# Criss-cross attention on 8 images: weights from energies computed a second time, statistics and weights beside the averages, residual added last

## The chip, the cores and the metric

The kernel runs on one core of a Trainium2 chip. The metric is device time in microseconds (us) of one execution. A profile is one execution recorded by the hardware profiler; its times are in us unless marked ns. Engine names: PE is TensorE (PEld its weight loads), ACT is ScalarE, DVE is VectorE, POOL is GpSimd, SP is SyncE, which here only issues DMAs.

## The reference

For each image the output is `gamma * out + x`, where `out` averages the values `v` along the row and along the column of every pixel, with one softmax over both (cut to what matters; 8 images, 512 channels, 96 x 96 pixels, 64 channels for q and k):

```python
q = einsum('nchw,oc->nohw', x, wq) + bq
k = einsum('nchw,oc->nohw', x, wk) + bk
v = einsum('nchw,oc->nohw', x, wv) + bv
e_row = einsum('ncyx,ncyi->niyx', q, k)
e_col = einsum('ncyx,ncix->niyx', q, k)
e_col = where(diag, -1e30, e_col)
attn = softmax(concatenate([e_row, e_col], axis=1), axis=1)
a_row, a_col = attn[:, :96], attn[:, 96:]
out = einsum('niyx,ncyi->ncyx', a_row, v) + einsum('niyx,ncix->ncyx', a_col, v)
return gamma * out + x
```

## The kernel before

All five engines run streams written out by hand and joined by semaphores; an engine takes its instructions strictly in the order of its stream. Inside an image, 24 **blocks** of 4 lines (NB = 24, L = 4, 384 pixels) are the unit of work.

- **Projection** (`project`): a block of x (768 KB, issued on ACT's queue) is scaled, split into two f16 halves (`split_hi` on ACT, `split_lo` on DVE), and multiplied: 12 matmuls of 384 columns for q and k (L805), 36 of 512 columns for v (L813). Values go to DRAM (`store_v`, 256 KB three times a block). Row energies of the block (L824, f32) are made at once, their maximum (L628) and exponentials (L468) taken, and the exponentials stored to DRAM (L268).
- **Weights of an image** (`weights`), a stage of its own after the 24 projection blocks: column energies (L872 adds the masked diagonal, L876 the products, four f32 matmuls for one of 24 parts), from `qk_col`, a copy that POOL turns to column order (L383); maxima, exponentials (kept in `col_exp`) and sums; then a short chain that joins row and column statistics into one factor each; then POOL multiplies the kept column exponentials by the factor (L389), PE transposes them (L894), ACT and DVE cut them into two f16 halves (L528, L743); then the same for the row exponentials, read back from DRAM (L327, L400, L910, L534, L755). L381 to L403 is POOL's part, L866 to L911 PE's.
- **Averages** (`step`): 192 steps an image: for each of 4 channel groups g, 24 column steps, then 24 row steps. A step is 12 f16 matmuls of 96 columns (L847) on one loaded piece of v (192 KB, ring of four slots, L276). A column step is copied to `kept` (even ones by ACT L484, odd by DVE L641). For a row step SP loads the residual piece of x into a ring of four slots `res` (L284), POOL adds `kept` to it (L414), DVE adds the row average (L635), SP stores it (L288).

The order of the work: in a loop over images, `weights(m-1)` runs alone, then the 24 projection blocks of image m, each with the average steps of image m-1 that `slots()` gives it: 12 column steps in each of two blocks, 6 row steps in each of four, for each g. Ahead of the loop, image 0 is projected alone; behind it come the weights and the 192 steps of image 7.

```python
            with pe.Fori(1, N) as m:
                weights(m - 1, True)
                for b, g, row, js in slots():
                    project(m, b, quarters([(m - 1, g, row, j) for j in js]))
            weights(N - 1, False)
```

PE waits before a row step with j of 3 or more until DVE has written the output of step j-3 (L834), and DVE waits for POOL's sum, which waits for the residual.

## Time and profile before

| what | value |
|---|---|
| median of 3 runs | 4958.1 us (4948.25 to 4961.8) |
| the profiled execution | 4959.07 us, span 4956.9 us |
| mean granted TensorE clock | 0.825 |
| busy share of PE, DVE, ACT, POOL | 82%, 52%, 38%, 26% |
| moved by DMA | 971.06 MB, mean 196 GB/s |

A matmul is pipelined and its modelled end is later than the start of the next, so the spacing of matmuls tells PE's pace, not the duration of one. The granted clock is a fraction of 2.4 GHz: 1.00 is 2.4 GHz, 0.50 is 1.2 GHz, and a mean between says that both levels occurred in the stretch. The time is a sum of stages that follow each other, so it is read by stages: with the windows view, which gives each engine's busy time, the clock and the DMA rate in chosen stretches.

### The profile page before, as it was taken

To read this page: it belongs to the slowest core of one execution; us is meant where nothing else is said; L and a number is where in the kernel's file an instruction comes from. 1 tells how busy PE (TensorE), PEld (TensorE's weight loads), DVE (VectorE), ACT (ScalarE), POOL (GpSimd) and SP (SyncE) were. 2 spreads that over 40 slices of the span, in tenths; PEclk is the share of its full clock that TensorE was granted. 3 is DMA by queue.
4 is the path that set the end of the run, shared out by engine and by line. 5 is a ranking of instruction groups with operands and counts; after the bars stand their busy time and mean duration, and the time that the engine had idled before them with its cause. 6 is when DMAs were issued, how large, how long until landed. Compare 5 with 4: busy or idle time off the path is not lost.

```text
span 4956.9 us, 102476 instructions
## 1 busy us (share of the span) xinstructions
PE 4080.3 (82%) x33838; PEld 2622.3 (53%) x33838; DVE 2560.3 (52%) x4190; ACT 1887.3 (38%) x4339; POOL 1264.4 (26%) x1358
## 2 busy tenths in 40 slices
PE   7997888878887888878888788887888878888565
PEld 3555555545555555555555555555555555555454
DVE  4555555645556455555554555555555555556332
ACT  3544334333334333343343433334343343334210
POOL 0013222422224222242112421133122332224323
PEclk9987999679995899959998599976999778996555
DMA  4534888358882678727787178863788548883677
GB/s 121 146 94 129 244 245 249 118 171 243 249 240 88 203 242 248 236 63 239 238 243 226 57 242 244 245 190 93 239 249 243 154 128 243 254 248 99 181 224 227
DMA packets 1064949, 971.06 MB, mean 196 GB/s; under 512 B 68048, under 2 KB 990160, under 8 KB 1064400
## 3 DMA queue, kind: packets, MB, share of 16 engines
q1 hardware_dynamic: 963024, 813.17, 54.8%
q10 hardware_dynamic: 101376, 151.01, 10.3%
q8 instruction: 291, 4.77, 0.4%
q14 instruction: 258, 2.11, 0.1%
HBM read 633.61 MB, written 330.30 MB: 194 GB/s over the span
## 4 chain that ended last, share of the span: by engine, by line
DMA 34%; PE 30%; POOL 9%; issue 9%; DVE 8%; SPq 7%; ACT 3%; DVEq 0%; POOLq 0%; ACTq 0%
DMA out<-res 14%; DMA res<-in_x 12%; PE bank L813 12%; PE bank L847 7%; PE bank L876 6%; POOL res L414 5%; DVE x_amax L596 4%; DMA v_slot<-v_dram 4%; DMA row_st<-row_exp_dram 4%; POOL kept L389 3%; ACT row_st L468 3%; SPq L276 3%; PE bank L872 2%; POOL res L400 2%; SPq L284 1%
## 5 line engine op out<-in xcount | busy, mean ns | idle before, releaser
L414 POOL TENSOR_TENSOR res<-res,kept 128x384 f32<-128x384 f32 x768 | 787.7, 1026 | 2899.9 <-DMA res<-in_x 2899.1
L635 DVE SCALAR_TENSOR_TENSOR res<-bank,u_row,res 128x384 f32<-128x384 f32 x768 | 474.3, 618 | 1250.4 <-POOL res L414 1184.4
L813 PE MATMUL bank<-wv_hi,xh 128*128 128x512 f16 x2304 | 885.5, 384 | 0.0
L813 PE MATMUL bank<-wv_lo,xh 128*128 128x512 f16 x2304 | 882.4, 383 | 0.0
L813 PE MATMUL bank<-wv_hi,xl 128*128 128x512 f16 x2304 | 881.4, 383 | 0.0
L621 DVE SCALAR_TENSOR_TENSOR v_st<-bank,v_st 128x512 f16<-128x512 f32 x576 | 395.6, 687 | 561.3 <-ACT v_st L475 560.2
L468 ACT ACTIVATE row_st<-bank,stats 96x96 f32<-96x96 f32 x768 | 248.8, 330 | 1071.1 <-DVE stats L628 1071.1
L847 PE MATMUL bank<-roww_hi,v_slot 96*128 96x96 f16 x6144 | 546.9, 219 | 104.3 <-DVE res L635 101.9
L475 ACT ACTIVATE v_st<-bank 128x512 f16<-128x512 f32 x576 | 343.3, 596 | 691.3 <-PE bank L813 690.3
L805 PE MATMUL bank<-xh,wqk_hi 128*128 128x384 f16 x768 | 314.6, 410 | 326.8 <-DVE xl L614 326.8
L847 PEld LDWEIGHTS bank<-roww_hi,v_slot 96*128 96x128 f16 x6144 | 464.6, 105 | 159.2 <-DVE res L635 118.9
L847 PE MATMUL bank<-colw_hi,v_slot 96*128 96x96 f16 x6144 | 489.2, 215 | 69.1 <-DMA v_slot<-v_dram 54.8
L484 ACT ACTIVATE kept<-bank,gbv,u_col 128x384 f32<-128x384 f32 x384 | 376.6, 1007 | 399.6 <-PE bank L847 223.0
L847 PEld LDWEIGHTS bank<-colw_hi,v_slot 96*128 96x128 f16 x6144 | 441.5, 103 | 99.0 <-DMA v_slot<-v_dram 30.1
L847 PE MATMUL bank<-roww_lo,v_slot 96*128 96x96 f16 x3072 | 491.4, 219 | 0.0
L847 PE MATMUL bank<-colw_lo,v_slot 96*128 96x96 f16 x3072 | 459.4, 215 | 0.0
L641 DVE TENSOR_SCALAR kept<-bank,u_col,gbv 128x384 f32<-128x384 f32 x384 | 358.4, 933 | 138.4 <-PE bank L847 123.9
L448 ACT ACTIVATE xh<-x_ring,sc_tab 128x1536 f16<-128x1536 f32 x192 | 300.1, 1563 | 264.7 <-DVE sc_tab L610 261.5
L813 PEld LDWEIGHTS bank<-wv_hi,xl 128*128 128x128 f16 x2304 | 226.5, 98 | 280.4 <-issue 12.6
L614 DVE SCALAR_TENSOR_TENSOR xl<-x_ring,sc_tab,xh 128x1536 f16<-128x1536 f32 x192 | 346.3, 1804 | 1.6 <-ACT xh L448 1.6
L813 PEld LDWEIGHTS bank<-wv_lo,xh 128*128 128x128 f16 x2304 | 228.1, 99 | 212.9 <-issue 9.3
L813 PEld LDWEIGHTS bank<-wv_hi,xh 128*128 128x128 f16 x2304 | 227.2, 99 | 214.1 <-issue 10.6
(115 smaller groups left out, 6025.8 us busy)
## 6 DMA issues: line engine op xcount, KB each, us to landing
v_slot<-v_dram SPq DMA_DIRECT2D x1536, 192.0 KB, 3.5
x_ring<-in_x ACTq DMA_DIRECT2D x192, 768.0 KB, 7.0
v_dram<-v_st SPq DMA_DIRECT2D x576, 256.0 KB, 3.6
res<-in_x SPq DMA_DIRECT2D x768, 192.0 KB, 3.8
out<-res SPq DMA_DIRECT2D x768, 192.0 KB, 3.8
row_exp_dram<-row_st SPq DMA_DIRECT2D x192, 144.0 KB, 3.7
row_st<-row_exp_dram SPq DMA_DIRECT2D x192, 144.0 KB, 2.1
x_ring<-in_wvT SPq DMA_DIRECT2D x1, 1024.0 KB, 5.5
```

Source lines behind the costliest of these rows:

```text
L414: pool.tensor_tensor(res[:, j % RR, :], res[:, j % RR, :], kept[:, j * BL:(j + 1) * BL], ALU.add).then_inc(s_radd, 1)
L448: act.activation(xh[:, b % 2, :, :].rearrange("p c n -> p (c n)"), x_ring[:, b % XR, :], ACT.Copy, scale=sc_tab[:, b, 0:1]).then_inc(s_xh, 1)
L468: last = act.activation(row_st[:, b % 2, r * S:(r + 1) * S], er_ps[:, r * S:(r + 1) * S], ACT.Exp, bias=row_nmax[:, at:at + 1], accum_out= ...
L475: act.activation(v_st[:, j, :, 0, :], v_ps[(b * GR + j) % 2].rearrange("p (g c) -> p g c", g=CH), ACT.Copy, scale=1.0 / P_SCALE).then_inc( ...
L484: act.activation(kept_by_col[:, j * L:(j + 1) * L, :], b_ps[j % 3].rearrange("p (l n) -> p l n", l=L), ACT.Identity, scale=u_col[:, 0:1], ...
L614: dve.scalar_tensor_tensor(out=xl[:, b % 2, :, :].rearrange("p c n -> p (c n)"), in0=x_ring[:, b % XR, :], scalar=sc_tab[:, b, 0:1], in1=x ...
L621: dve.scalar_tensor_tensor(out=v_st[:, j, :, 1, :], in0=v_ps[(b * GR + j) % 2].rearrange("p (g c) -> p g c", g=CH), scalar=1.0 / P_SCALE, ...
L635: dve.scalar_tensor_tensor(out=res[:, j % RR, :], in0=b_ps[j % 3], scalar=u_row[:, j:j + 1], in1=res[:, j % RR, :], op0=ALU.mult, op1=ALU. ...
L641: dve.tensor_scalar(kept_by_col[:, j * L:(j + 1) * L, :], b_ps[j % 3].rearrange("p (l n) -> p l n", l=L), u_col[:, 0:1], gbv[:, g:g + 1], ...
L805: last = pe.matmul(qk_ps, w[:, c, :], v[:, b % 2, c, :], start=c == 0 and i == 0, stop=c == CH - 1 and i == 2)
L813: last = pe.matmul(v_ps[(b * GR + j) % 2], v[:, b % 2, c, j * P:(j + 1) * P], w[:, c, :], start=c == 0 and i == 0, stop=c == CH - 1 and i ...
L847: last = pe.matmul(b_ps[j % 3][:, r * S:(r + 1) * S], v[:, r, half, :], a[:, j * L + r, :], start=i == 0, stop=i == 2)
```

## The change

`weights` is gone. Row exponentials are no longer stored or read back, and column exponentials are no longer kept: both are overwritten where they lie in PSUM, and only maxima and sums stay. Five parts take the place of `weights`:

- `col_stats(m)`: column energies for the statistics alone, directly from `qk_all` with a stride (no turned copy of q; POOL copies k with the stride). Beside part i stands column step i of group g = 3 of image m-1.
- `combine(m)`: the chain, now ending in the logarithm of the softmax's denominator (ACT takes Exp, Ln, Exp; two table loads), cut into three bf16 parts; the parts, in both orders, go to DRAM and come back on three partitions of `log_col` and `log_row`. The first 8 row steps of g = 3 stand between.
- `col_weights(m)`: column energies a second time, in the other orientation, with the diagonal and minus the logarithm added by a bf16 matmul (`ones3` by `log_col`); ACT's Exp of that is the weight, which ACT and DVE cut into two f16 halves. The other 16 row steps of g = 3 stand between.
- `row_weights(m-1)`: at the top of the next turn of the loop, the same for rows, beside the 24 column steps of g = 0.
- `slots(k)`: the 24 projection blocks now carry the 120 steps that are left: rows of g = 0, then columns and rows of g = 1 and 2; 8 column steps in each of three blocks, 4 row steps in each of six.

Row steps change too: DVE adds the row average to `kept` in place, and POOL adds the result to the residual last. PE waits for DVE's sum, no longer for the residual. SP stores row step j-2 and loads the residual of j+1 at step j (before: j-1 and j+2).

```diff
+ROW_BLOCKS = 6
+COL_BLOCKS = 3
+STATS_STEPS = 8
...
+def beside(steps, i):
+
+    n = len(steps) - STATS_STEPS
+    return steps[STATS_STEPS + i * n // NB:STATS_STEPS + (i + 1) * n // NB] if steps else []
...
-                    if j > 0:
-                        store_out(k, g, j - 1)
-                    if j + 2 < NB:
-                        load_res(k, g, j + 2)
+                    if j >= 2:
+                        store_out(k, g, j - 2)
+                    if j + 1 < NB:
+                        load_res(k, g, j + 1)
...
@@ gpsimd
+                pool.wait_ge(s_rsum, k * (CH * NB) + (SEED + g * NB + j + 1))
+                pool.tensor_tensor(res[:, j % RR, :], res[:, j % RR, :], kept[:, j * BL:(j + 1) * BL],
+                                   ALU.add).then_inc(s_out, 1)
...
@@ scalar
+            def combine(m):
+                act.wait_ge(s_dve, m * CHAIN + SHIFT_AT)
                 act.activation(row_nmax, row_nmax, ACT.Exp).then_inc(s_fexp, 1)
+                act.activation(col_sum, col_sum, ACT.Exp).then_inc(s_fexp, 1)
+                act.wait_ge(s_dve, m * CHAIN + SUM_AT)
+                act.activation(row_nmax, row_sum, ACT.Ln).then_inc(s_ln, 1)
+                act.wait_ge(s_ln, m + 1)
+                act.activation(col_sum, row_nmax, ACT.Exp, scale=-1.0).then_inc(s_lnexp, 1)
+                for i in range(2):
+                    act.wait_ge(s_cut[i], m + 1)
+                    act.dma_start(log_dram[i, m].rearrange("k a b -> a k b"), log_cut[i][:, :, :]).then_inc(s_lst[i], 16)
+                for i, row in enumerate((log_col, log_row)):
+                    act.wait_ge(s_lst[i], m * 16 + 16)
...
+                    act.dma_start(row, log_dram[i, m].rearrange("k a b -> k (a b)")).then_inc(s_lin[i], 16)
+
+            def col_weights(m):
+                def hi(i):
+                    act.wait_ge(s_cwx, m * NB + (i + 1))
                     act.activation(colw_hi[:, i * L:(i + 1) * L, :], e_ps[i % 4].rearrange("p (l n) -> p l n", l=L),
                                    ACT.Copy, scale=g_col[:, 0:1]).then_inc(s_cwhi, 1)
+
+                act.wait_ge(s_g, m + 1)
+                for i in range(NB):
+                    act.wait_ge(s_cwe, m * NB + (i + 1))
+                    act.activation(e_ps[i % 4], e_ps[i % 4], ACT.Exp).then_inc(s_cwx, 1)
+                    if i > 0:
+                        hi(i - 1)
+                hi(NB - 1)
...
@@ vector
+                    dve.scalar_tensor_tensor(out=kept[:, at], in0=b_ps[j % 3], scalar=u_row[:, j:j + 1],
+                                             in1=kept[:, at], op0=ALU.mult, op1=ALU.add).then_inc(s_rsum, 1)
...
+            def col_weights(m, steps):
+                def column_k(i):
+                    if i < KL:
+                        dve.wait_ge(s_ec, m * NB + NB)
+                    else:
+                        dve.wait_ge(s_cwe, m * NB + (i - KL + 1))
+                    dve.tensor_copy(k_low[i % KL][:, :].rearrange("p (l y) -> p l y", l=L),
+                                    k_by_col[:, i * L:(i + 1) * L, :]).then_inc(s_kw, 1)
+
+                column_k(0)
                 for i in range(NB):
+                    if i + 1 < NB:
+                        column_k(i + 1)
+                    dve.wait_ge(s_cwhi, m * NB + (i + 1))
                     dve.scalar_tensor_tensor(out=colw_lo[:, i * L:(i + 1) * L, :].rearrange("p l n -> p (l n)"),
                                              in0=e_ps[i % 4], scalar=g_col[:, 0:1],
                                              in1=colw_hi[:, i * L:(i + 1) * L, :].rearrange("p l n -> p (l n)"),
                                              op0=ALU.mult, op1=ALU.subtract).then_inc(s_cwlo, 1)
+                    for s in beside(steps, i):
+                        step(*s)
...
@@ tensor
                     if j >= 3:
-                        pe.wait_ge(s_out, k * (CH * NB) + (SEED + g * NB + j - 2))
+                        pe.wait_ge(s_rsum, k * (CH * NB) + (SEED + g * NB + j - 2))
...
+            def col_stats(m, steps):
...
+                    pe.matmul(e_ps[i % 4], ident_bf[:, :], neg_diag[:, :, :].rearrange("p l n -> p (l n)"),
+                              start=True, stop=False)
+                    for r in range(L):
+                        line = slice(r * S, (r + 1) * S)
+                        last = pe.matmul(e_ps[i % 4][:, line], q_by_col[:, i * L + r, :], k_low[i % KL][:, line],
+                                         start=False, stop=r == L - 1)
+                    last.then_inc(s_ec, 1)
+                    if steps:
+                        step(*steps[i])
...
+            def col_weights(m, steps):
+                pe.wait_ge(s_g, m + 1)
+                pe.wait_ge(s_lin[0], m * 16 + 16)
+                for i in range(NB):
+                    if i >= 4:
+                        pe.wait_ge(s_cwlo, m * NB + (i - 3))
+                    pe.wait_ge(s_kw, m * NB + (i + 1))
+                    pe.matmul(e_ps[i % 4], ident_bf[:, :], neg_diag[:, :, :].rearrange("p l n -> p (l n)"),
+                              start=True, stop=False)
+                    pe.matmul(e_ps[i % 4], ones3, log_col[:, i * BL:(i + 1) * BL], start=False, stop=False)
+                    for r in range(L):
+                        line = slice(r * S, (r + 1) * S)
+                        last = pe.matmul(e_ps[i % 4][:, line], k_low[i % KL][:, line], q_by_col[:, i * L + r, :],
+                                         start=False, stop=r == L - 1)
+                    last.then_inc(s_cwe, 1)
+                    for s in beside(steps, i):
+                        step(*s)
...
             with pe.Fori(1, N) as m:
-                weights(m - 1, True)
-                for b, g, row, js in slots():
-                    project(m, b, quarters([(m - 1, g, row, j) for j in js]))
+                row_weights(m - 1, half(m - 1, 0, False), True)
+                for b, steps in slots(m - 1):
+                    project(m, b, quarters(steps))
+                col_stats(m, half(m - 1, CH - 1, False))
+                combine(m, half(m - 1, CH - 1, True))
+                col_weights(m, half(m - 1, CH - 1, True))
```

In `row_weights`, POOL copies k for part i when PE has done the energies of part i-2, and PE's part i is one `ones3` matmul and four f32 matmuls, then column step i; ACT and DVE do as in `col_weights`, DVE without the copy of k. `col_stats(0)`, `combine(0)` and `col_weights(0)` run before the loop without steps, and `row_weights(7)` behind it.

Three places in the order of instructions are spoken of below. The first is DVE's stream where the column weights are made, before: the start of the run of lower halves (L743), each from one PSUM bank; nothing in the run but the next image's block work makes anything that PE's transposes wait for.

```order
L743 SCALAR_TENSOR_TENSOR colw_lo<-bank3,g_col,colw_hi 96x384 [waits colw_hi_ready]
L600 ISA
L601 TENSOR_REDUCE tiny<-bank4 1x1 [waits x_amax_transposed]
L603 TENSOR_SCALAR pow_row<-tiny 1x1 [waits block_max_ready]
L605 TENSOR_SCALAR tiny<-tiny 1x1
L743 SCALAR_TENSOR_TENSOR colw_lo<-bank5,g_col,colw_hi 96x384 [waits colw_hi_ready]
```

The same place now (L796 is the copy of k that PE's next energies wait for, L804 the lower half, L678 a row step of the averages):

```order
L796 COPY k_low0<-qk_all 64x384 [waits col_energy_ready]
L796 COPY k_low1<-qk_all 64x384 [waits col_energy_ready]
L804 SCALAR_TENSOR_TENSOR colw_lo<-bank3,g_col,colw_hi 96x384 [waits colw_hi_ready]
L796 COPY k_low0<-qk_all 64x384 [waits col_weight_energy_ready]
L804 SCALAR_TENSOR_TENSOR colw_lo<-bank0,g_col,colw_hi 96x384 [waits colw_hi_ready]
L676 REGISTER_ALU
L678 SCALAR_TENSOR_TENSOR kept<-bank5,u_row,kept 128x384 [waits average_ready]
```

A copy of k for a later part now stands in DVE's stream behind the lower half of an earlier part. The second place is ACT's stream in the same stage, now (L546 is the Exp, in place in PSUM; L540 the upper half):

```order
L546 ACTIVATE bank3<-bank3 96x384 [waits col_weight_energy_ready,g_ready]
L546 ACTIVATE bank0<-bank0 96x384 [waits col_weight_energy_ready]
L540 ACTIVATE colw_hi<-bank3,g_col 96x384 [waits col_weight_exp_ready]
L546 ACTIVATE bank1<-bank1 96x384 [waits col_weight_energy_ready]
L540 ACTIVATE colw_hi<-bank0,g_col 96x384 [waits col_weight_exp_ready]
```

The upper half of a part (bank3) stands behind the Exp of the next part (bank0). The third place is PE's stream in `col_stats`, now (L956 the diagonal, L960 the f32 energies, L927 the averages):

```order
L956 MATMUL bank0<-neg_diag,ident_bf 96x384 [waits k_column_ready_for_stats,col_sum_ready]
L960 MATMUL bank0<-k_low1,qk_all 96x96 x4
L260 REGISTER_ALU
L927 MATMUL bank7<-colw_hi,v_slot1_50 128x96 [waits v_loaded1,col_average_even_kept]
L927 MATMUL bank7<-colw_lo,v_slot1_50 128x96
L927 MATMUL bank7<-colw_hi,v_slot1_50 128x96 x2
```

Before, the energies of that stage followed each other with nothing between; now the 12 matmuls of a step stand between two of them.

## Rows read from the trace of the kernel before

**Rows 1.** Windows: start:end, length; busy us (count) of PE, PEld, DVE, ACT, POOL; clock; DMA share; GB/s.

```profile
0.00:323.00 323.00, 288.10 (x1518) 147.19 (x1518) 161.56 (x253) 146.16 (x331) 3.98 (x16) 1.00 0.46 131
323.00:441.00 118.00, 87.50 (x423) 64.46 (x424) 72.41 (x147) 51.35 (x167) 58.18 (x70) 0.53 0.19 54
441.00:916.00 475.00, 411.94 (x3807) 254.15 (x3805) 246.29 (x378) 183.90 (x380) 99.50 (x98) 0.93 0.81 242
4623.00:4957.00 334.00, 198.08 (x2304) 173.24 (x2304) 103.40 (x144) 48.03 (x48) 95.26 (x96) 0.53 0.76 225
```

**Rows 2.** Windows inside a weights stage: energies, chain, a piece of the energies.

```profile
323.00:374.00 51.00, 47.36 (x216) 35.50 (x216) 35.22 (x73) 23.80 (x115) 18.30 (x22) 0.54 0.15 46
374.00:382.00 8.00, 1.50 (x6) 0.85 (x7) 5.97 (x21) 0.98 (x3) 0.95 (x2) 0.50 0.33 98
344.00:374.00 30.00, 28.90 (x132) 21.64 (x130) 21.47 (x44) 14.20 (x69) 10.81 (x13) 0.50 0.00 1
```

**Rows 3.** Windows: two blocks with column steps, four with row steps.

```profile
441.00:481.00 40.00, 38.55 (x424) 25.55 (x422) 23.13 (x32) 21.58 (x32) 0.00 (x0) 0.98 0.66 194
481.00:563.00 82.00, 68.09 (x586) 40.55 (x587) 41.46 (x70) 26.64 (x67) 25.04 (x24) 0.94 0.89 274
```

**Rows 4.** The chain that ended last: two projection blocks alone, two parts of energies, a step run.

```profile
288.81 1.67 DVE x_amax L596
...
300.78 1.67 DVE x_amax L596
...
345.29 1.52 PE bank L876 x8
347.30 1.52 PE bank L876 x8
...
4638.99 7.92 PE bank L847 x96
```

**Rows 5.** Windows of 2 us in the last steps, columns as above.

```profile
4720.00:4722.00 2.00, 1.42 (x31) 1.19 (x28) 1.54 (x2) 1.00 (x1) 0.00 (x0) 1.00 0.78 224
...
4888.00:4890.00 2.00, 2.00 (x28) 1.92 (x26) 1.00 (x2) 1.00 (x1) 0.00 (x0) 0.50 0.70 212
```

**Rows 6.** Lines by form: engine, operation, tiles, shapes, count, busy us, mean ns, idle before.

```profile
L484 ACT ACTIVATE kept<-bank,gbv,u_col 128x384 f32<-128x384 f32 x384 | 376.6, 1007 | 399.6 <-PE bank L847 223.0 <-POOL res L414 175.0
L528 ACT ACTIVATE colw_hi<-bank,g_col 96x384 f16<-96x384 f32 x192 | 109.7, 577 | 82.5 <-PE bank L894 77.0
L521 ACT ACTIVATE kept<-kept 96x384 f32<-96x384 f32 x96 | 50.3, 524 | 116.3 <-DVE kept L688 116.3
L743 DVE SCALAR_TENSOR_TENSOR colw_lo<-bank,g_col,colw_hi 96x384 f16<-96x384 f32 x192 | 114.8, 611 | 28.4 <-ACT colw_hi L528 26.7
L635 DVE SCALAR_TENSOR_TENSOR res<-bank,u_row,res 128x384 f32<-128x384 f32 x768 | 474.3, 618 | 1250.4 <-POOL res L414 1184.4 <-PE bank L847 63.4
L641 DVE TENSOR_SCALAR kept<-bank,u_col,gbv 128x384 f32<-128x384 f32 x384 | 358.4, 933 | 138.4 <-PE bank L847 123.9
L669 DVE COPY k_col<-qk_col 64x384 f32<-64x384 f32 x192 | 67.7, 356 | 21.3 <-issue 12.5 <-POOL qk_col L383 3.6
L383 POOL COPY qk_col<-qk_all 128x384 f32<-128x384 f32 x192 | 159.3, 832 | 549.4 <-ACT k_low L458 313.3 <-PE bank L876 236.1
L432 ACT ACT_TABLE_LOAD x1 | 1.3, 1283 | 0.8 <-PEq L943 0.8
```

**Rows 7.** Timeline of PE where image 0's energies begin.

```profile
325.54 0.36 PE L872 MATMUL bank<-neg_diag,ident_bf 96*96 96x384 bf16 x1 [2.63 <-ACT row_st L468]
...
326.68 0.55 PE L872 MATMUL bank<-neg_diag,ident_bf 96*96 96x384 bf16 x1
```

**Rows 8.** The page's DMA issues: count, KB each, median us from issue to landing.

```profile
out<-res SPq DMA_DIRECT2D x768, 192.0 KB, 3.8
row_exp_dram<-row_st SPq DMA_DIRECT2D x192, 144.0 KB, 3.7
row_st<-row_exp_dram SPq DMA_DIRECT2D x192, 144.0 KB, 2.1
```

More of the change, by code:

```diff
@@ L427, in _ @@
+            col_stats(0)
+            with pool.Fori(1, N) as m:
+                row_weights(m - 1)
+                for b, steps in slots(m - 1):
+                    for s in steps:
+                        step(*s)
+                col_stats(m)
+                for s in half(m - 1, CH - 1, True):
+                    step(*s)
+            row_weights(N - 1)
+            for g in range(CH):
+                for s in half(N - 1, g, True):
+                    step(*s)
         @block.scalar
@@ L537, in _ @@
+                    if i == 12 and more:
+                        split_hi(k + 1, 0)
+                hi(NB - 1)
             act.wait_ge(s_wlo, 2)
@@ L902, in weights, with row_weights @@
+            def row_weights(k, steps, more):
+                pe.wait_ge(s_cwlo, k * NB + NB)
+                pe.wait_ge(s_lin[1], k * 16 + 16)
                 for i in range(NB):
```

560 lines of the change are left out of this document (285 added, 275 removed).

## The prediction

> **What bounds the kernel now.** I read the windows by stage first, since the run is a sum of stages. The reader is to see four kinds [rows 1]: the projection of image 0 alone (323 us, clock 1.00), a weights stage (118 us, clock 0.53, DMA at 54 GB/s), a turn's 24 blocks with 192 average steps beside them (475 us, clock 0.93, 242 GB/s), and the last 192 steps alone (334 us, clock 0.53). 323 + 8 x 118 + 7 x 475 + 334 = 4926; the span is 4956.9 and the profiled execution 4959.07, so later turns are some 4 us longer than this first one, which I carry as 4 us a turn. The sum below is made against 4959; the median of the runs, 4958.1, is the same within 0.02%.
>
> Then I read what ends each stage. Blocks with column steps are PE's: 38.55 of 40 us busy [rows 3]. Blocks with row steps are DMA's: 274 GB/s, PE 68 of 82 us, and DVE's row sum stands idle for 1184 us behind POOL's residual addition [rows 3, 6]. Inside the weights stage the energies take 51 us, with PE busy for 28.9 of 30 us of them, at clock 0.50 [rows 2].
>
> **That clock is the heart of the case.** A projection at full length gets 1.00, but the energies (f32, 64 rows) stay at 0.50, which is 1.2 GHz, for 50 us of dense work, after PE had stood idle for 2.6 us [rows 2, 7]. The first part of image 0 still ran at 2.4 GHz: its diagonal starts at 325.54, the next part's at 326.68, so 1.14 us a part, against 2.01 us later (345.29 to 347.30) [rows 4, 7]. Average steps alone are near an edge: dense ones reach 1.00 now and then, others stay at 0.50 with 2.00 of 2.00 us busy [rows 5]. At 1.2 GHz a step takes 7.92 / 8 = 0.99 us of PE [rows 4].
>
> **The change, part by part.** It removes all of the 118 us stages, and takes 72 of the 192 steps out of the blocks. In their place stand four stages in a turn, which I cost one by one.
>
> *Blocks.* A block without steps takes 300.78 - 288.81 = 12.0 us [rows 4]. A warm step I take at 0.55: half of the cold 0.99 and 0.05 for the change between kinds. A column block takes up to 20 us with 12 steps now [rows 3], 12.0 + 12 x 0.55 = 18.6 by this; with 8 it is 16.4, say 16.5; six of them, 99 us. A row block now takes 20.5 us at 274 GB/s, 5.6 MB [rows 3]; it loses two steps of 3 x 192 KB (1.2 MB) and a store of 144 KB [rows 8], so 4.25 MB at the same rate is 15.5 us. PE's own need is 12.0 + 4 x 0.55 = 14.2, the lower end; the upper end is 16.5, if the in-order DMA queue still makes PE wait for v. I take 15.5, where the transfers lie; 18 blocks, 279 us. Together 378 us.
>
> *Row weights beside 24 column steps.* A part is one bf16 matmul of 384 columns and four f32 ones, like a part of the energies today: 2.01 us cold. The step adds 0.99: 3.0 us of PE. ACT's Exp, upper half and half a column copy are 0.52 + 0.58 + 0.50 = 1.6, DVE's share 0.61 + 0.47, POOL's copy under 0.83 [rows 6]; all are under PE's 3.0. The buffers let PE run four parts ahead, so PE ends this stage: 24 x 3.0 = 72, with a hand-over of 3 us as today's 2.6 [rows 7], 75 us. It goes where 39 us of a weights stage and 24 steps were.
>
> *Column statistics beside 24 column steps.* Again 2.01 + 0.99 on PE, over ACT and DVE's some 1.6 to 1.8: 75 us with the hand-over. PE does arrive warm from the blocks, but it first waits for the last block's maximum and exponentials, the same kind of wait after which the energies fell to 0.50 [rows 7]; so I take 0.50. POOL's strided copy of k (0.83) is hidden under PE's 3.0. The removed copy of q costs nothing, for it was hidden too.
>
> *The chain.* Today 8 us [rows 2]. It gains two table loads of 1.28 [rows 6], some eight short DVE operations (2 us), and a store and a load through DRAM, priced by the row exponentials' 3.7 and 2.1 [rows 8]: 19 us; with 8 row steps between, 20. Lower end 8, if the steps would have taken that on PE anyhow; upper end 28, if eight steps at the last stage's 2.5 us come on top of the old chain.
>
> *Column weights beside 16 row steps.* Here the order matters more than any busy time. ACT's upper half of part i stands behind the Exp of part i+1, DVE's copy of k for part i+2 stands behind the lower half of part i and its row step, and PE's part i+2 waits for that copy. So one part's work runs in a ring: PE's energies, Exp, upper half, lower half, row step, copy, PE again. PE's part has a second 384-column matmul here: 2.01 + 0.41 = 2.42 cold. The 0.41 is 2.01 less the four f32 ones with their drain. Then 0.52 + 0.58 + 0.61 + two thirds of 0.62 + the copy [rows 6]. The copy was 0.356 contiguous; now it reads with a stride, and DVE's strided write costs 0.93 - 0.62 = 0.31 more than a contiguous one [rows 6], so I take 0.67, between 0.36 and 0.83. The ring is 5.21 us, 24 x 5.21 = 125, with 2 us of end 127. Hand-overs between engines are counted at nothing, so this errs low. For image 0, without row steps, 4.80 x 24 + 2 = 117. PE is busy for 3.1 of 5.2 us, so it stays cold.
>
> *PE's strided reads.* Energies now read q from its row order with a stride of 384 bytes, which no PE row of before shows. Bounds: nothing, to the ratio of strided to contiguous on ACT, 1007 / 577 = 1.75 [rows 6], on 1.6 us of f32 a part: 1.2 us. I take nothing: one of the eight f32 passes takes 1.52 / 8 = 0.19 us for 96 columns, 2.0 ns a column [rows 4], about the 832 / 384 = 2.2 ns at which POOL reads the same tile with the same stride.
>
> The Trainium skill ("Advanced Engine Details and Errata", Memory Cachelines) says that SBUF accesses which each fall on another 16-byte line lose performance; DVE's and ACT's strided rows here agree, and for PE no run here shows it yet. By the rule the sum goes towards the third rival.
>
> *Residual last.* PE no longer waits for the residual, which is in the blocks' 15.5. In the last stage stores and loads alternate as before (four slots, 3.8 us to land [rows 8]), so I leave a row step there as it is; 24 column steps are gone from it: 334 - 24 = 310.
>
> **The sum.** A turn: 75 + 378 + 75 + 20 + 127 + 4 = 679, against 597 today. Ahead of the loop: 323 + 51 (statistics alone, 24 x 2.01 + 3) + 19 + 117 = 510. 510 + 7 x 679 + 75 + 310 + 2 = 5650 us, **14% slower**. In words: 118 us of cold work becomes 297 us of cold work, and the blocks give back only 97.
>
> **The rivals.**
>
> 1. *PE runs at 2.4 GHz in the new stages too.* For it: averages fill them, and dense averages do reach 1.00 [rows 5]. Against: two thirds of each part are the f32 kind that stayed at 0.50 for all of its 50 us. A part then takes 1.14 + 0.55 = 1.7, about ACT's own: 44 us for each of row weights and statistics; the ring 5.21 - 1.07 = 4.14, 101 us; a turn 590, ahead of the loop 470, all 4956, no change. With the row blocks also at PE's pace (14.2, less 7 x 23): 4790, **3% faster**. It decides from where the three stages together fall under some 200 us a turn. Chance 0.08: 0.06 faster, 0.02 the same. The Trainium skill ("TensorE: Matmul & The Clock Gate", Why this matters for your kernels) has it that a TensorE kept continuously busy comes to its full rate; the energies' 0.50 at 28.9 of 30 us busy disagree.
> 2. *The ring is not closed* and column weights follow PE: 24 x (2.42 + 0.66) = 74 for 125, and 58 for 115 ahead of the loop: 5235. For it: four PSUM banks; against: the order of DVE's and ACT's streams. Chance 0.10.
> 3. *Strided reads slow PE*: 1.2 us x 24 x 16 stages (statistics and column weights of 8 images) = 461: 6110. For it: every other engine pays. Against: the pass is slow already. Chance 0.12 at full price.
> 4. *The residual's move does nothing*: the one DMA queue still holds v behind stores, row blocks at 16.5: 5775. For it: a landing of 3.8 us against a step every 3.9; against: four slots of v are loaded ahead. Chance 0.10.
>
> **How the numbers follow.** My forecast, 5650, has 0.60. The range 5230 to 6050 takes in the second and fourth rival and most of the third; outside are the first (0.08), a part of the second and the third at full price, under 0.2. Slower by over 0.3%, about what a measurement here can tell from no change, in all but the first: 0.92; faster 0.06, the same 0.02.
>
> **What would show it.** Windows of the new profile: the three stages at clock 0.5 and 70 to 80, 70 to 80 and 120 to 135 us; blocks near 378 us with PE close to 1.00 and DVE no longer waiting for POOL. Column weights: DVE's copy of k as what ends PE's waits, every 5 us. If the clock is 1.00 there, or PE in column weights is busy throughout, the forecast falls.

## The result: 5507 us, 11% slower

The changed kernel takes 5507.2 us (median of 4 runs, 5498.9 to 5514.7) against 4953.2 us for the kernel before beside it: a ratio of 1.112, 95% interval 1.110 to 1.114. The forecast was 5650 (5230 to 6050). The profiled execution has a span of 5508.9 us and a mean granted clock of 0.758 (before 0.825); DMA moved 916.73 MB (before 971.06).

The same view as [rows 1], windows by stage, of the changed kernel: first image 0 without steps (statistics, chain, column weights), then one turn (row weights, blocks, statistics, chain, column weights), then the next turn's row weights and blocks, and the last steps. The 5 us left out, from 1154 to 1159, are PE's wait ahead of the row weights. The columns are start:end, length, busy us (count) of PE, PEld, DVE, ACT and POOL, clock, DMA share, GB/s.

```profile
325.00:375.00 50.00, 48.80 (x216) 36.89 (x216) 24.30 (x46) 22.57 (x113) 18.11 (x23) 0.52 0.07 21
375.00:390.00 15.00, 1.33 (x5) 0.78 (x5) 7.29 (x28) 4.05 (x7) 0.00 (x0) 0.50 0.08 15
390.00:503.00 113.00, 61.09 (x240) 39.98 (x240) 24.59 (x46) 22.89 (x48) 0.96 (x2) 0.50 0.00 0
503.00:578.00 75.00, 74.24 (x503) 59.13 (x504) 27.38 (x43) 32.94 (x59) 11.13 (x22) 0.50 0.28 82
578.00:943.00 365.00, 348.27 (x2957) 206.53 (x2954) 213.03 (x332) 164.66 (x362) 82.42 (x74) 0.99 0.81 243
943.00:1014.00 71.00, 71.00 (x512) 59.25 (x512) 34.68 (x59) 32.61 (x120) 18.36 (x23) 0.50 0.23 68
1014.00:1034.00 20.00, 9.24 (x99) 8.14 (x96) 12.61 (x35) 3.84 (x7) 6.85 (x7) 0.59 0.81 219
1034.00:1154.00 120.00, 77.73 (x431) 54.63 (x431) 32.16 (x60) 22.89 (x48) 19.14 (x16) 0.50 0.25 76
1159.00:1237.00 78.00, 74.52 (x506) 59.33 (x507) 26.69 (x40) 33.17 (x60) 12.06 (x24) 0.50 0.30 88
1237.00:1605.00 368.00, 350.34 (x2953) 207.09 (x2951) 211.80 (x332) 164.61 (x362) 84.44 (x74) 0.98 0.80 241
5197.00:5509.00 312.00, 176.85 (x2013) 155.15 (x2010) 92.87 (x133) 35.33 (x36) 95.30 (x96) 0.51 0.77 226
```

Read it as a sum again. The reader is to see three things. The clock is 0.50 in statistics, row weights and column weights (0.52 in image 0's statistics), even where PE is busy for 71.00 of 71 us. The blocks now are PE's: 348 of 365 us at 0.99, and their DMA rate is still that of before, on fewer bytes. And one stage is nobody's: in the column weights PE is busy for 78 of 120 us, DVE for 32, ACT for 23.

What stands there is told by the view of waits (engine, line, releaser: us in total, times, longest):

```profile
DVE colw_lo L804 <- ACT colw_hi L540: 730.8, 184, 10.1
PE bank L991 <- DVE k_low L796: 340.6, 176, 2.8
```

and by two timelines of this stage, DVE's and one row of PE's (start, us, engine, line, operation, tiles, shapes; in brackets the idle time before and its releaser):

```profile
1049.61 0.61 DVE L804 SCALAR_TENSOR_TENSOR colw_lo<-bank,g_col,colw_hi 96x384 f16<-96x384 f32 x1 [3.66 <-ACT colw_hi L540]
1050.15 0.60 DVE L678 SCALAR_TENSOR_TENSOR kept<-bank,u_row,kept 128x384 f32<-128x384 f32 x1
1050.78 0.47 DVE L796 COPY k_low<-qk_all 64x384 f32<-64x384 f32 x1
1054.97 0.61 DVE L804 SCALAR_TENSOR_TENSOR colw_lo<-bank,g_col,colw_hi 96x384 f16<-96x384 f32 x1 [3.71 <-ACT colw_hi L540]
1055.61 0.47 DVE L796 COPY k_low<-qk_all 64x384 f32<-64x384 f32 x1
1059.81 0.61 DVE L804 SCALAR_TENSOR_TENSOR colw_lo<-bank,g_col,colw_hi 96x384 f16<-96x384 f32 x1 [3.72 <-ACT colw_hi L540]
```

```profile
1051.40 0.53 PE L991 MATMUL bank<-neg_diag,ident_bf 96*96 96x384 bf16 x1 [2.81 <-DVE k_low L796]
```

Lower halves start 5.36 us apart where a row step stands between them, and 4.84 without one. Each engine waits for the one before it in the ring. PE's idle time ahead of a part ends with DVE's copy of k; it is 2.8 us where no row step fills PE's time before it, and 1.2 or 1.7 us where one does.

The wait that was largest on DVE before, the row sum behind POOL's residual [rows 6], is gone (L678 now, from the page; 181.6 us idle in all). POOL's addition, which waited for the residual alone before, now waits for the residual and for DVE's sum:

```profile
L380 POOL TENSOR_TENSOR res<-res,kept 128x384 f32<-128x384 f32 x768 | 878.7, 1144 | 3073.8 <-DMA res<-in_x 2000.7
L678 DVE SCALAR_TENSOR_TENSOR kept<-bank,u_row,kept 128x384 f32<-128x384 f32 x768 | 468.9, 612 | 181.6 <-PE bank L927 153.8
```

### The profile page after: what moved, and what is told of

Same layout as the page of the kernel before. It is cut to its first block, busy times and chain, and to the rows that moved or that the text cites. A ratio compares the mean times of both kernels' runs of the same rounds, so it can differ in the third digit from the quotient of the medians.

```text
span 5508.9 us, 107909 instructions
## 1 busy us (share of the span) xinstructions
PE 4722.2 (86%) x35950; PEld 3155.5 (57%) x35950; DVE 2584.8 (47%) x4246; ACT 2064.7 (37%) x4755; POOL 1135.5 (21%) x1167
## 2 busy tenths in 40 slices
DMA packets 1026951, 916.73 MB, mean 166 GB/s; under 512 B 66816, under 2 KB 952064, under 8 KB 1026304
## 4 chain that ended last, share of the span: by engine, by line
PE 60%; issue 16%; DMA 12%; DVE 7%; SPq 2%; ACT 2%; POOL 1%; POOLq 0%; DVEq 0%; ACTq 0%
PE bank L894 23%; PE bank L927 15%; DMA out<-res 6%; PE bank L960 5%; PE bank L1012 5%; DVE x_amax L636 5%; DMA res<-in_x 3%; PE bank L903 2%; DMA v_slot<-v_dram 2%; PE bank L1009 2%; PE bank L996 1%; PE bank L956 1%; PE bank L877 1%; POOL res L380 1%; PE bank L873 1%
## 5 line engine op out<-in xcount | busy, mean ns | idle before, releaser
L380 POOL TENSOR_TENSOR res<-res,kept 128x384 f32<-128x384 f32 x768 | 878.7, 1144 | 3073.8 <-DMA res<-in_x 2000.7
L927 PE MATMUL bank<-colw_hi,v_slot 96*128 96x96 f16 x6144 | 685.5, 247 | 61.4 <-DMA v_slot<-v_dram 45.2
L927 PE MATMUL bank<-roww_hi,v_slot 96*128 96x96 f16 x6144 | 634.9, 231 | 97.5 <-DMA v_slot<-v_dram 91.8
L927 PEld LDWEIGHTS bank<-colw_hi,v_slot 96*128 96x128 f16 x6144 | 560.9, 121 | 142.3 <-issue 81.3
L927 PE MATMUL bank<-colw_lo,v_slot 96*128 96x96 f16 x3072 | 614.4, 248 | 0.0
L927 PEld LDWEIGHTS bank<-roww_hi,v_slot 96*128 96x128 f16 x6144 | 512.4, 112 | 174.3 <-DVE kept L678 73.4
L927 PE MATMUL bank<-roww_lo,v_slot 96*128 96x96 f16 x3072 | 558.3, 231 | 0.0
L678 DVE SCALAR_TENSOR_TENSOR kept<-bank,u_row,kept 128x384 f32<-128x384 f32 x768 | 468.9, 612 | 181.6 <-PE bank L927 153.8
L804 DVE SCALAR_TENSOR_TENSOR colw_lo<-bank,g_col,colw_hi 96x384 f16<-96x384 f32 x192 | 117.7, 613 | 730.8 <-ACT colw_hi L540 730.8
L467 ACT ACTIVATE bank<-bank,stats 96x96 f32<-96x96 f32 x768 | 230.6, 300 | 606.3 <-DVE stats L668 606.3
L991 PE MATMUL bank<-neg_diag,ident_bf 96*96 96x384 bf16 x192 | 101.8, 530 | 388.5 <-DVE k_low L796 340.6
L546 ACT ACTIVATE bank<-bank 96x384 f32<-96x384 f32 x192 | 89.7, 467 | 866.9 <-PE bank L996 866.9
L927 PEld LDWEIGHTS bank<-colw_lo,v_slot 96*128 96x128 f16 x3072 | 369.8, 120 | 4.6 <-issue 0.4
```

Of the source, the lines that this page charges most:

```text
L380: pool.tensor_tensor(res[:, j % RR, :], res[:, j % RR, :], kept[:, j * BL:(j + 1) * BL], ALU.add).then_inc(s_out, 1)
L678: dve.scalar_tensor_tensor(out=kept[:, at], in0=b_ps[j % 3], scalar=u_row[:, j:j + 1], in1=kept[:, at], op0=ALU.mult, op1=ALU.add).then_in ...
L927: last = pe.matmul(b_ps[j % 3][:, r * S:(r + 1) * S], v[:, r, half_at, :], a[:, j * L + r, :], start=i == 0, stop=i == 2)
```

## The experiments

The theory that went into them: the time comes from (a) the closed ring in the column weights, (b) cold TensorE work that is longer than what it replaces, and less of it comes back from the blocks than is moved out of them. Rivals: the strided reads of q, the clock, the residual's new place. Ratios are to the kernel before, run on the same chip.

### The ring opened

DVE copies k for part i+2 ahead of the lower half of part i, so the copy no longer stands behind it:

```diff
                 column_k(0)
+                column_k(1)
                 for i in range(NB):
-                    if i + 1 < NB:
-                        column_k(i + 1)
+                    if i + 2 < NB:
+                        column_k(i + 2)
```

> The changed kernel with DVE's copy of k for column weights issued one part earlier (the copy for part i+2 stands ahead of the lower half of part i). Theory, the closed ring: the copy no longer waits for the lower half, so the stage follows PE, 24 x 3.1 = 74 us for 120, and 58 us for 113 ahead of the loop: 5507 - 7 x 46 - 55 = about 5130 us. Rival, the stage is bound by something else (v loads, DVE's row steps, the residual): column weights stay within 10 us of 120, time 5430 or more.

Measured: 5137.6 us (4 runs), ratio 1.039 (1.036 to 1.041), 370 us less than the changed kernel. Windows of image 0's column weights (no steps) and of image 1's (16 row steps):

```profile
389.00:449.00 60.00, 59.59 (x239) 39.71 (x239) 24.06 (x44) 21.85 (x46) 0.25 (x1) 0.50 0.00 1
...
981.00:1056.00 75.00, 74.87 (x432) 54.53 (x432) 32.24 (x59) 22.53 (x48) 20.23 (x16) 0.50 0.41 126
```

The same instructions take 60 us instead of 113 and 75 instead of 120, and PE is busy throughout. PE's wait for k, 340.6 us in the closed ring, no longer stands in the view of waits. So the ring, an order of two lines in DVE's stream, is two thirds of the loss of 554 us, and at PE's pace image 0's stage costs 60, near the prediction's 58.

### The residual's place alone, in the kernel before

Only the order of the two additions, with the store and load steps that belong to it:

```diff
-                    if j > 0:
-                        store_out(k, g, j - 1)
-                    if j + 2 < NB:
-                        load_res(k, g, j + 2)
+                    if j >= 2:
+                        store_out(k, g, j - 2)
+                    if j + 1 < NB:
+                        load_res(k, g, j + 1)
...
-                    dve.scalar_tensor_tensor(out=res[:, j % RR, :], in0=b_ps[j % 3], scalar=u_row[:, j:j + 1],
-                                             in1=res[:, j % RR, :], op0=ALU.mult, op1=ALU.add).then_inc(s_out, 1)
+                    dve.scalar_tensor_tensor(out=kept[:, at], in0=b_ps[j % 3], scalar=u_row[:, j:j + 1],
+                                             in1=kept[:, at], op0=ALU.mult, op1=ALU.add).then_inc(s_rsum, 1)
```

> The kernel before with only the residual moved last (DVE adds to kept in place, POOL adds the residual, PE waits for DVE's sum, the DMA queue's order of the change). Theory, row blocks were held by the DMA rate: 5.25 MB a block at some 270 GB/s is 19.4 us for 20.3, 16 blocks in 7 turns: 4953 - 100 = about 4850 us. Rival, PE's wait for the residual held them: row blocks fall to PE's 12.0 + 6 x 0.55 = 15.3 us, time about 4400 us. Second rival, the last stage's alternation of stores and loads is what decides: no change, 4953.

Measured: 4946.8 us (10 runs), ratio 1.000 (0.9986 to 1.002): no difference. Of the three expected times, 4850, 4400 and 4953, it is the last. The window of the first turn's blocks and the wait that took the old one's place (views of windows and of waits):

```profile
441.00:916.00 475.00, 409.29 (x3809) 251.35 (x3806) 248.24 (x380) 185.93 (x383) 107.34 (x98) 0.94 0.81 243
```

```profile
PE bank L848 <- DMA v_slot<-v_dram: 455.0, 316, 5.3
```

The stage is 475 us as in [rows 1], at 243 GB/s for 242. Inside it the time has moved. DVE's maximum of x, taken once a block, shows the length of blocks: the first row block of four takes 15.3 us on the mean, PE's own need (12.0 + 6 x 0.55), instead of 19.8, but the first column block behind four row blocks takes 29.0 instead of 19.8. Before, PE waited for DVE's row sums (113.8 us in all) and for DVE's halves of x (326.8); now it waits for v, through the same queue. So what the row blocks gained, the next column blocks gave back. That the queue's transfers set the sum of both is argued from the equal length and rate; no run takes bytes alone away. The expectation's own reason for no change, the last stage, is not what the trace shows.

### The residual's place undone, in the changed kernel

The reverse of that edit, in the changed kernel: POOL adds the residual first again, the queue stores j-1 and loads j+2.

```diff
-                    dve.scalar_tensor_tensor(out=kept[:, at], in0=b_ps[j % 3], scalar=u_row[:, j:j + 1],
-                                             in1=kept[:, at], op0=ALU.mult, op1=ALU.add).then_inc(s_rsum, 1)
+                    dve.wait_ge(s_radd, k * (CH * NB) + (SEED + g * NB + j + 1))
...
+                    dve.scalar_tensor_tensor(out=res[:, j % RR, :], in0=b_ps[j % 3], scalar=u_row[:, j:j + 1],
+                                             in1=res[:, j % RR, :], op0=ALU.mult, op1=ALU.add).then_inc(s_out, 1)
```

> The changed kernel with the residual's place undone: GpSimd adds it to the column average ahead of the row step, VectorE adds the row average to that, and the queue stores row step j-1 and loads the residual of j+2, as in the kernel before. Theory 1 (the row blocks come down to TensorE's 14.35 us because fewer bytes cross them, 4.25 MB against 5.6; the residual's place is worth nothing, as it was alone in the kernel before): blocks 364 to 368, 5507 within 0.5%. Theory 2 (the prediction's fourth rival turned round: with the residual first TensorE waits again for v and res through the one queue): row blocks up to 16.5, 18 x 2.1 = 38 us a turn, 7 x 38 = 270: up to 5775. Rival 3 (GpSimd's sum then runs ahead of the row average and no longer ends the last stage's chain): up to 60 us less in the last 192 steps, 5450.

Measured: 5557.7 us (4 runs), ratio 1.122 (1.119 to 1.125): 50 us more than the changed kernel. None of the three had it. Its windows of chain and blocks:

```profile
1017.00:1043.00 26.00, 9.86 (x103) 8.55 (x100) 14.17 (x36) 4.05 (x7) 8.19 (x9) 0.50 0.73 202
...
578.00:946.00 368.00, 347.88 (x2951) 206.11 (x2948) 213.38 (x332) 164.40 (x361) 88.10 (x74) 0.99 0.80 240
```

The blocks of this turn are 368 for 365 (373 for 368 on the mean of seven turns, from the row weights' last part to the first of the statistics), so most of their fall from 475 is not the residual's place. A part of it is: row blocks are no longer at PE's pace. They take 14.25 to 17.26 us, 14.89 on the mean of 105, by the starts of DVE's maximum of x; with the residual last they take 14.25 to 14.67, mean 14.35. Two starts of this run:

```profile
747.96 1.74 DVE L638 TENSOR_REDUCE x_amax<-x_ring 128x1 f32<-128x1536 f32 x1
...
763.48 1.74 DVE L638 TENSOR_REDUCE x_amax<-x_ring 128x1 f32<-128x1536 f32 x1
```

Of the 10 us a turn that this makes over 18 row blocks, the changed kernel gives 3 back in the two column blocks that follow row blocks (18.25 us on the mean, here 16.64). The chain is 26 for 20. PE's first column weight starts at 1042.23, and the timeline of PE says why; the lines below it are the same place in the changed kernel, and its second part:

```profile
1042.23 0.53 PE L990 MATMUL bank<-neg_diag,ident_bf 96*96 96x384 bf16 x1 [9.30 <-DVE k_low L795]
```

```profile
1033.43 0.56 PE L991 MATMUL bank<-neg_diag,ident_bf 96*96 96x384 bf16 x1 [6.20 <-DMA log_parts<-log_dram]
...
1035.93 0.56 PE L991 MATMUL bank<-neg_diag,ident_bf 96*96 96x384 bf16 x1
```

With the residual first, DVE's copy of k stands in its stream behind the eighth row step, that behind POOL's sum, that behind the residual's load. With the residual last the row step needs only PE, and the stage waits for the logarithm to come back from DRAM. At one place the residual first is the better order. POOL's copy of k for the row weights stands behind POOL's last additions if the residual is added last, and PE waits for that copy longer (the changed kernel, then this run):

```profile
1159.53 0.55 PE L1009 MATMUL bank<-log_parts,ones 3*96 3x384 bf16 x1 [6.32 <-POOL k_low L392]
```

```profile
1165.67 0.55 PE L1008 MATMUL bank<-log_parts,ones 3*96 3x384 bf16 x1 [3.02 <-POOL k_low L394]
```

By the starts of PE's parts, on the mean of the six whole turns, the chain is 4.3 us longer with the residual first, the blocks 4.7, row and column weights 1.3 together, and the wait ahead of the row weights 3.1 shorter. That is 7.2 us a turn, and 7 x 7.2 = 50.

### The clock: dense matmuls added

Two, and in a second kernel four, extra f16 matmuls ahead of each part of statistics and row weights, into a bank that the part overwrites:

```diff
+            def fill(i):
+                for c in range(4):
+                    pe.matmul(bank[(3, 0, 1, 2)[i % 4]][:, 0:BL], wv_hi[:, c % CH, 0:P], wv_hi[:, c % CH, P:P + BL],
+                              start=True, stop=True)
...
+                    fill(i)
```

Two of them:

> The changed kernel with two f16 matmuls of 128 rows by 128 by 384 columns (their result is overwritten) ahead of each part of the column statistics and the row weights. They cost 0.64 us a part at 1.2 GHz, 0.32 at 2.4. Theory, these two stages are slow only because of their 1.2 GHz: if the fill brings the clock to 1.00, a part falls from 3.0 to 2.0 us, 16 stages of 24 parts: 5507 - 380 = about 5130 us. If it does not, a part is 3.65: about 5750 us. Rival, the clock is not what bounds them: clock 1.00 but parts stay near 3 us, 5500 or more.

Measured: 5757.9 us (2 runs), ratio 1.164 (1.161 to 1.167); the clock stayed at 0.50 in both stages, and the time is the one expected for that case. Four of them:

> The same with four such matmuls a part: 1.28 us a part at 1.2 GHz, 0.64 at 2.4. With the clock at 1.00 a part is 1.7 + 0.64 = 2.35 us, about 5260 us; at 0.50 it is 4.3 us, about 6000 us. Rival, the clock is not what bounds them: clock 1.00 and 5500 or more.

Measured: 5788.3 us (one run), mean clock 0.781: between the cases expected, for the clock was at 1.00 only in part. Windows of image 1's statistics, of image 1's row weights, and of a later image's row weights:

```profile
1002.00:1075.00 73.00, 73.00 (x595) 57.41 (x595) 33.39 (x57) 32.48 (x119) 18.14 (x22) 0.91 0.22 63
...
1222.00:1327.00 105.00, 103.28 (x586) 68.46 (x584) 26.68 (x40) 32.85 (x58) 11.07 (x22) 0.50 0.20 60
...
4052.00:4121.00 69.00, 67.64 (x581) 46.82 (x581) 25.42 (x38) 30.64 (x57) 11.57 (x22) 0.80 0.29 87
```

Image 1's row weights, which come after the half idle column weights, stay at 0.50; two of the later ones rise after part of the stage, and take 69 us instead of 105. The Trainium skill ("TensorE: Matmul & The Clock Gate", Why this matters for your kernels) has it that a TensorE kept continuously busy comes to its full rate; the 103.28 of 105 us busy at 0.50 disagree. The statistics come straight out of the blocks. Image 1's hold 2.4 GHz for most of the stage, but they are no shorter than without the fills (73 and 71 us); those of the other six images have a clock of 0.61 to 0.89 and take 75 to 93 us, so the expectation further below that puts all seven at 0.91 and 74 us takes image 1 for all. The PE timeline of image 1, with the weight loads (PEld) of the f32 passes, shows what holds them:

```profile
1031.33 0.82 PE L949 MATMUL bank<-wv_hi 128*128 128x384 f16 x4
1031.98 0.33 PE L962 MATMUL bank<-neg_diag,ident_bf 96*96 96x384 bf16 x1
1032.24 1.39 PEld L966 LDWEIGHTS bank<-k_low,qk_all 64*96 64x96 f32 x8 [0.29 <-issue]
1032.24 1.55 PE L966 MATMUL bank<-k_low,qk_all 64*96 64x96 f32 x8
...
1034.25 0.82 PE L949 MATMUL bank<-wv_hi 128*128 128x384 f16 x4
```

The f16 and bf16 matmuls run at the fast clock's durations (the diagonal 0.33 us, against 0.52 in the changed kernel's statistics), the eight f32 passes do not: 1.55 us, against 0.92 in image 0 of the kernel before, where q lay contiguous (timeline of that kernel, the row that [rows 7] leave out):

```profile
325.83 0.92 PE L876 MATMUL bank<-k_col,qk_col 64*96 64x96 f32 x8
```

### The stride of q

In both column stages q is read from 96 neighbouring values, once in the changed kernel and once in the one with four fills. Those are not the columns that the reference asks for; number and shape of the matmuls stay:

```diff
-                        last = pe.matmul(e_ps[i % 4][:, line], q_by_col[:, i * L + r, :], k_low[i % KL][:, line],
+                        last = pe.matmul(e_ps[i % 4][:, line], qk_all[0:CQ, i * BL + r * S:i * BL + (r + 1) * S], k_low[i % KL][:, line],
```

> The changed kernel, with q in both column stages read as 96 neighbouring values instead of 96 values 384 bytes apart (the columns are then not the ones that the reference asks for; the work is the same in number and shape). Theory: at a granted clock of 0.50 the stride is free for TensorE, since eight strided f32 passes took 1.59 to 1.61 us there, like eight contiguous ones: 5507 us, within 0.5%, statistics 71 us and column weights 120 us as before. Rival (the third of the prediction, strided reads slow TensorE): up to 460 us less, about 5050, with the eight passes well under 1.5 us.

Measured: 5506.2 us (2 runs), ratio 1.110 (1.108 to 1.113): the same as with the stride, 5507. At 1.2 GHz the stride is all but free (a part of the statistics takes 2.95 us with it and 2.92 without, by PE's starts), and the prediction's third rival falls.

With the four fills:

> The kernel with four added f16 matmuls ahead of each part (5788 us), with q read contiguously in both column stages (again not the columns that the reference asks for). There the statistics of images 1 to 7 ran at clock 0.91 and still took 74 us. Theory: the strided q holds the eight f32 passes at 1.55 us where the clock is 1.00; contiguous, they take 0.92, a part of the statistics 2.3 in place of 2.95, so statistics of about 58 us and 7 x 15 = 105 us less in all: about 5685. Rival (the passes are slow for another reason, f32 or the mix with other matmuls): eight passes stay near 1.55 and the time near 5788.

Measured: 5761.0 us (one run). The expected pace came, the expected total did not. PE's timeline and the window of image 1's statistics:

```profile
1059.56 0.33 PE L962 MATMUL bank<-neg_diag,ident_bf 96*96 96x384 bf16 x1
1059.82 0.75 PEld L966 LDWEIGHTS bank<-k_low,qk_all 64*96 64x96 f32 x8 [0.29 <-issue]
1059.82 0.92 PE L966 MATMUL bank<-k_low,qk_all 64*96 64x96 f32 x8
...
1061.84 0.33 PE L962 MATMUL bank<-neg_diag,ident_bf 96*96 96x384 bf16 x1
```

```profile
1002.00:1064.00 62.00, 62.00 (x608) 45.73 (x607) 34.25 (x58) 32.60 (x119) 18.16 (x22) 0.87 0.26 75
```

The passes are at 0.92, their weight loads at 0.75 for 1.39, and a part at 2.28 us for 2.92. In this stage q is the operand that PE loads as weights, so it is the loading that the stride holds. The seven statistics stages together take 482 us for 580, and 98 us less is near the 105 expected. But the total fell by 27 us only: the two stages of row weights that had risen to the fast clock in the run with the stride (69 us instead of 105, 72 together) stay at 0.50 here. When the clock rises in that stage is not settled by these runs, one execution of each; that the stride held the passes is.

### Nothing beside the cold stages

The kernel with the ring opened, but all 192 steps of an image in the blocks again, as in the kernel before:

```diff
-    for g, row, n in ((0, True, ROW_BLOCKS), (1, False, COL_BLOCKS), (1, True, ROW_BLOCKS), (2, False, COL_BLOCKS),
-                      (2, True, ROW_BLOCKS)):
-        for u in range(n):
+    for g in range(CH):
+        for row, n in ((False, 2), (True, 4)):
+            for u in range(n):
...
-                col_stats(m, half(m - 1, CH - 1, False))
-                combine(m, half(m - 1, CH - 1, True))
-                col_weights(m, half(m - 1, CH - 1, True))
+                col_stats(m, [])
+                combine(m, [])
+                col_weights(m, [])
```

> The changed kernel with the ring of the column weights opened (5137.6 us) and nothing beside statistics, chain and weights: all 192 average steps of an image lie in the 24 blocks again, 12 column steps in each of two and 6 row steps in each of four, for each group, as in the kernel before. Theory (the steps beside the cold stages are worth having, because the blocks are bound by DMA): row weights and statistics 24 x 2.01 + 3 = 51 each, chain 15, column weights 58 as for image 0, together 175; blocks as before, 475, or 475 x 917/971 = 450 if the 54 MB that no longer go through DRAM show there in full; a turn of 629 to 654; 323 + 51 + 15 + 58 ahead, 51 + 334 behind: 5235 to 5410. Rival (a step costs the same 1 us wherever it stands, so nothing was gained by moving): 5137 or less.

Measured: 5346.1 us (2 runs), ratio 1.078 (1.075 to 1.081): 208 more than with the steps beside, so the overlap is worth 30 us a turn. The time lies in the range of the theory, 5235 to 5410. Windows of one turn (statistics, chain, column weights, row weights, blocks):

```profile
970.00:1020.00 50.00, 48.11 (x215) 36.35 (x213) 25.31 (x48) 22.25 (x108) 17.97 (x22) 0.50 0.06 18
1020.00:1034.00 14.00, 1.77 (x6) 0.93 (x6) 6.29 (x26) 3.58 (x6) 0.00 (x0) 0.50 0.08 16
1034.00:1094.00 60.00, 59.76 (x240) 39.82 (x239) 24.02 (x44) 21.68 (x46) 0.08 (x1) 0.50 0.00 1
1094.00:1147.00 53.00, 49.37 (x223) 37.26 (x223) 19.06 (x33) 22.34 (x50) 12.95 (x24) 0.50 0.10 31
1147.00:1612.00 465.00, 404.70 (x3810) 249.53 (x3810) 248.69 (x379) 186.46 (x386) 107.20 (x98) 0.96 0.80 240
```

Here the change's parts come apart. Weights from energies computed again, with nothing beside them, take 177 us (163 us of PE work at a clock of 0.50, 14 us of chain) where a weights stage was 118. The blocks are 10 us shorter (465 for 475); that this is the transfers that are spared was not tested by itself.

### Where the kernel before was slow in that stage

The row half of its weights stage read the exponentials back through two slots. In this version of the kernel before they get four, multiplied in place:

```diff
-        row_weight = [res[0:S, i, :] for i in range(2)]
+        row_part = [row_st[:, 0, :], row_st[:, 1, :], res[0:S, 0, :], res[0:S, 1, :]]
...
-                    if i >= 2:
-                        sp.wait_ge(s_rw, k * NB + (i - 1))
-                    sp.dma_start(row_st[:, i % 2, :], row_exp_dram[k, :, i, :]).then_inc(s_rin[i % 2], 16)
+                    if i >= 4:
+                        sp.wait_ge(s_rwT, k * NB + (i - 3))
...
+                    sp.dma_start(row_part[i % 4], row_exp_dram[k, :, i, :]).then_inc(s_rin[i % 4], 16)
```

> The kernel before, with one edit: the row exponentials that come back from DRAM get four slots instead of two, and GpSimd multiplies them in place (two slots are row_st, two are the part of res that held the products). Before, the row half of a weights stage took 41 us with GpSimd idle for 18.0 us behind that load and busy for 21.0. Theory: the load's latency of 2.1 us on two slots sets the pace of 1.6 us a part; with four slots GpSimd's 0.88 a part does, 24 x 0.88 + 2 = 23 us, 18 us less in each of 8 stages, 8 x 18 = 144: about 4805, 3% faster than before. Rival: the chain through TensorE's transposes and the reload behind them takes its place, 1.2 us a part: 4880. Second rival: blocks that start earlier give it back: 4950.

Measured: 4830.9 us (4 runs), ratio 0.974 (0.973 to 0.976): 2.6% faster than the kernel before, and the fastest version here. POOL's multiplications in the row half of one weights stage, by the lines view (busy us, mean ns, idle before), first before, then with four slots:

```profile
L400 POOL TENSOR_TENSOR res<-row_st,res 96x384 f32<-96x384 f32 x24 | 21.0, 881 | 18.4 <-DMA row_st<-row_exp_dram 18.0
```

```profile
L396 POOL TENSOR_TENSOR res<-res 96x384 f32<-96x384 f32 x12 | 11.3, 943 | 3.4 <-DMA res<-row_exp_dram 3.3
...
L396 POOL TENSOR_TENSOR row_st<-row_st,res 96x384 f32<-96x384 f32 x12 | 9.8, 823 | 1.9 <-DMA row_st<-row_exp_dram 1.5
```

The idle time falls from 18.4 to 5.3 us, so 13 us in each of 8 stages, 105 of the 130 measured. PE's transposes of the row half say the same: first to last they take 26 us for 39, 105 us over the eight stages. The rest stands in the blocks (23 us over all by the two traces), whose turns differ by more than that from each other (475 to 488 us before, 473 to 483 here), so no cause is shown for it. The row half ends at 1.1 us a part and not at POOL's 0.88, so the time lies between the theory's 4805 and the first rival's 4880.

## Why the prediction was right

**The sum holds, from the measured stages.** Ahead of the loop 503 us (510 predicted), seven turns of 661 on the mean, then row weights and the last steps, 378. 503 + 7 x 661 + 378 = 5508.

- *Column weights beside row steps*: 127 predicted, 120 measured; the ring was drawn as 5.21 us, and is 5.36 with a step and 4.84 without; (16 x 5.36 + 8 x 4.84) is 124, and the second part, whose k is ready beforehand, follows the first after 2.50 (1033.43 to 1035.93). That 5.21 came so near holds some luck: the copy of k takes 0.47 us where 0.67 was put, and about as much went to the hand-overs that were put at nothing (without a step PE's 2.50, Exp, upper half, lower half and copy make 4.6 of the 4.84). So the sum did not err low, as the prediction had it. For image 0 117 predicted, 113 measured. The second rival, an open ring, put the time at 5235; the run with the ring opened gave 5138.
- *Row weights and statistics*: 75 each; 78 and 71. The 5 us that PE waits ahead of the row weights, behind POOL's additions and its copy of k, were not priced; by luck the 4 us a turn that were carried over from before nearly cover them. The clock was the term that mattered, and it was 0.50, as [rows 2, 7] had shown for the energies alone.
- *The chain*: 20; 20 with steps, 15 without (19 predicted).
- *The last stage*: 310; 312.
- *The strided reads* were taken at nothing, with 6110 as the rival: next to nothing, by the run without the stride. The reason given, the pace of a column, does not bear on the statistics, where it is the load of weights that is strided; at 2.4 GHz that costs 0.6 us a part.
- *The blocks* were the mis-sized term: 378 predicted, 365 to 368 measured, some 80 of the 143 us by which the forecast was too high. I put row blocks at 15.5 us, "where the transfers lie", and gave 14.2, PE's own need, as the lower end. They run at PE's: three ends of a row block, by the maximum of x two blocks ahead, in DVE's timeline:

```profile
855.24 1.73 DVE L636 TENSOR_REDUCE x_amax<-x_ring 128x1 f32<-128x1536 f32 x1
...
869.50 1.74 DVE L636 TENSOR_REDUCE x_amax<-x_ring 128x1 f32<-128x1536 f32 x1
...
883.85 1.74 DVE L636 TENSOR_REDUCE x_amax<-x_ring 128x1 f32<-128x1536 f32 x1
```

  These are 14.26 and 14.35 us apart; column blocks are 16.53, as put. The rest is in column weights and statistics (7 and 4 us a turn under the forecast, 3 over it in row weights) and ahead of and behind the loop (some 15 us).
- *The residual last* was taken to act in the row blocks (against the fourth rival, 5775). It does, by less than was put: with the residual first they take 14.89 us and not the rival's 16.5, with it last 14.35. As much again comes from where nothing was put, 4 us of each chain through DVE's stream, and 3 us are lost ahead of the row weights. The chain's 20 held its part by luck: the wait of the row steps there was never priced.

**The first rival** (PE at 2.4 GHz, 4956) fails twice: the stages stay at 0.50, and where added work did raise the clock, image 1's statistics still took 73 us, since the strided passes do not follow it.

**The whole loss in three steps**, each a difference of two versions: from 4953 to 5346 for weights from energies computed again (with the residual last, which alone was worth nothing in the kernel before), to 5138 for the steps beside the cold stages, to 5507 for the ring. The overlap, as such, was a gain.

## What to carry to other kernels

When an engine makes an operand for another, look at what stands ahead of it in that engine's own stream, and follow the chain round: if it comes back to the consumer, the stage runs at the sum of all engines, and the busy shares (78, 32 and 23 of 120 us here) show nobody as the bound. Preparing the operand one part earlier is often all that is needed. And before work is recomputed to save a round trip through DRAM, see whether the trip is slow only for want of slots: two more slots were worth 2.6% here, the recomputation with nothing beside it cost 8%.

## What the hardware showed that was not expected

Here a strided load of TensorE's weights took the same time at both clocks. In the statistics q is loaded as weights, 4-byte values 384 bytes apart. Eight f32 passes with it take 1.62 to 1.64 us at a granted clock of 0.50 in the changed kernel, where contiguous ones take 1.59, and 1.55 at 1.00, where contiguous ones take 0.92, so the stride costs two thirds there. Their weight loads alone take 1.38 to 1.40 us at either clock with the stride; contiguous, 1.35 at 0.50 and 0.75 at 1.00. In the column weights q is the operand that streams through, at 0.50 throughout: 1.60 to 1.62 for 1.59. What its stride costs there at 1.00 no run shows. The Trainium skill ("Advanced Engine Details and Errata", Memory Cachelines) says that accesses which each fall on another 16-byte line lose performance; the 1.55 for 0.92 agrees, and the 1.63 for 1.59 shows a case in which next to nothing is lost. So a layout that looks free in a cold stage can be what keeps it from gaining when the clock rises.
